# Second stage of an attention and expert kernel, written anew: unrolled slots per expert, gate one expert ahead, router on two batches

## The chip, the cores and the metric

The kernel runs on one core of one Trainium2 chip. The metric is the device time of one execution in microseconds; before the change its median over three runs is 1136.69 us (1135.84 to 1136.96).

## The reference

Sixteen batches of 512 tokens with 128 features. A layer of attention comes first, then a mixture of eight experts, in which a router keeps two experts per token; every expert is computed for every token, and the weights of the six others are zero.

```python
def ffn(x, gate_w, gate_up_proj, down_proj):          # x: layernorm of the first layer's output
    hidden = x.reshape(-1, 128)
    routing_weights = softmax(hidden @ gate_w.T)      # 8 experts
    topk_weights, topk_indices = top_k(routing_weights, 2)
    topk_weights = topk_weights / (sum(topk_weights) + 1e-9)
    routed = zeros(N, 8); routed[rows, topk_indices] = topk_weights
    routed = routed / (sum(routed) + 1e-9)
    gate_up = einsum('th,ehq->teq', hidden, gate_up_proj)      # fp32, 256 columns per expert
    gate, up = split(gate_up, 2, axis=-1)
    expert_outputs = einsum('teq,eqh->teh', silu(gate) * up, down_proj)
    return sum(expert_outputs * routed[:, :, None], axis=1)

x = x + attention(layernorm(x), w_qkv)
x = x + ffn(layernorm(x), gate_w, gate_up_proj, down_proj)
```

## The kernel before

The first stage does the attention of all sixteen batches and leaves its result in SBUF (x_all); it is not changed. The second stage starts behind it in a block of its own. It walks over the batches with a loop whose body holds three batches, the first and last ones unrolled; every engine has its own program, and semaphores tie them. Per expert, TensorE makes gate and up of 512 tokens as three fp32r products each (high and low parts), ScalarE applies Silu to gate, GpSimd multiplies by the routing weight, VectorE multiplies by up, and TensorE adds the down product, which is fp32 in two instructions, two experts later. Between the experts of a batch stand parts of other batches' work: the statistics, centring, transposes and logits of the batch after the next, the routing weights of the next, and the transposes and the residual sum of the one before. The routing weights go to DRAM and come back spread over the 128 partitions.

Of the kernel before, what the change touches and what calls it, by code (L numbers as in the profile page):

```python
# [4 lines left out]
FP32 = mybir.dt.float32  # L5
# [5 lines left out]


class Step:


    def __init__(self, number, passes, unroll, least, most, batches):
        self.number, self.passes, self.unroll = number, passes, unroll
        self.least, self.most, self.batches = least, most, batches
        self.slot = least % unroll

    def buffer(self, ahead):

        return (self.least + ahead) % self.unroll

    def loads(self, ahead):


        return self.passes * 16 + 16 * ((self.least + ahead) // self.unroll + 1)

    def has(self, ahead):  # L30

        first, last = self.least + ahead, self.most + ahead
        assert (0 <= first and last < self.batches) or first == last or last < 0 or first >= self.batches
        return 0 <= first and last < self.batches

    def count(self, per_batch, ahead, k):

        least = per_batch * (self.least + ahead) + k  # L40
        if self.least == self.most:
            return max(least, 0)
        assert least > 0
        return self.number * per_batch + (per_batch * ahead + k)


def walk(engine, before, unroll, loops, after, batches):

    for s in before:
        yield Step(s, 0, unroll, s, s, batches)  # L50
    first = before[-1] + 1
    with engine.Fori(0, loops) as i:
        for k in range(first, first + unroll):
            yield Step(i * unroll + k, i, unroll, k, k + (loops - 1) * unroll, batches)
    for s in after:
        yield Step(s, 0, unroll, s, s, batches)


def attention_moe_kernel(
# [13 lines left out]
    NT = S // 128  # L73
# [111 lines left out]
    route_scratch = nc.dram_tensor("route_scratch", (3, E, NT, 128), FP32, kind="Internal").ap()  # L185

    with ExitStack() as whole:
# [9 lines left out]
        stood = sem("stood")  # L197

# [7 lines left out]
        w_gate_hi = sb("w_gate_hi", [128, E], FP32R)  # L206
        w_gate_lo = sb("w_gate_lo", [128, E], FP32R)
        earlier = sb("earlier", [128, NT, E, E], FP32)

        ln_var = sb("ln_var", [128, NT], FP32)  # L210
        minus_half = sb("minus_half", [128, NT], FP32)

        with ExitStack() as one:
# [5 lines left out]
            ln_mv = sb("ln_mv", [128, 2, NT, 2], FP32, one)  # L219
            ln_rstd = sb("ln_rstd", [128, 2, NT], FP32, one)  # L220
# [189 lines left out]
            def _(pool):  # L410
# [20 lines left out]
                for g in range(BEGIN, END):  # L431
                    b = batch_at(g, T_STATS)
                    if b is not None:
# [3 lines left out]
                        nc.gpsimd.tensor_tensor(ln_rstd[:, b % 2], ln_var[:], minus_half[:], ALU.pow).then_inc(rstd_done, 1)  # L437
# [42 lines left out]
                    if g == 3 * UNITS:  # L480

                        pool.wait_ge(moe_weights_in, 16 * (2 * E + 1))
                        nc.gpsimd.tensor_copy(w_gu_hi[:], w_gu[:])
                        nc.gpsimd.tensor_copy(w_gate_hi[:], w_gate[:]).then_inc(w_hi_done, 1)
                        pool.wait_ge(w_hi_done, 1)
                        nc.gpsimd.tensor_tensor(w_gu_lo[:], w_gu[:], w_gu_hi[:].bitcast(FP32), ALU.subtract)
                        nc.gpsimd.tensor_tensor(w_gate_lo[:], w_gate[:], w_gate_hi[:].bitcast(FP32), ALU.subtract)
# [239 lines left out]

        with ExitStack() as two:  # L730
            RING = 3
            ln_stats = sb("ln_stats2", [128, NT, nc.vector.BN_STATS_DIM], FP32, two)
            ln_mv = sb("ln_mv2", [128, NT, 2], FP32, two)
            ln_rstd = sb("ln_rstd2", [128, NT], FP32, two)
            xn = sb("xn2", [128, NT, H], FP32, two)
            xnT_hi = sb("xnT2_hi", [128, RING, S], FP32R, two)
            xnT_lo = sb("xnT2_lo", [128, RING, S], FP32R, two)
            top = sb("top", [128, NT], FP32, two)
            prob = sb("prob", [128, NT, E], FP32, two)
            norm = sb("norm", [128, NT], FP32, two)  # L740
            beats = sb("beats", [128, NT, E, E], FP32, two)
            ties = sb("ties", [128, NT, E, E], FP32, two)
            rank = sb("rank", [128, NT, E], FP32, two)
            route = sb("route", [128, E, NT], FP32, two)
            routeT = sb("routeT", [E * NT, 128], FP32, two)
            route_all = sb("route_all", [128, RING, E, S], FP32, two)
            gate_act = sb("gate_act", [128, 2, S], FP32, two)
            gate_wgt = sb("gate_wgt", [128, 2, S], FP32, two)
            hidden = sb("hidden", [128, 3, S], FP32, two)
            yT = sb("yT", [128, S], FP32, two)  # L750
            out_sb = sb("out_sb", [128, RING, NT, H], FP32, two)
# [4 lines left out]
            xT_ps = ps("xT_ps", [128, S], FP32, two)  # L756
            route_ps = ps("route_ps", [128, 512], FP32, two)
            yt_ps = ps("yt_ps", [128, S], FP32, two)
            logits = route_ps[:, 0:NT * E].rearrange("p (t e) -> p t e", t=NT)
            routeT_ps = route_ps[0:E * NT, 128:256]  # L760
# [5 lines left out]
            rstd_done = sem("rstd2_done", two)  # L766
            xn_done = sem("xn2_done", two)
# [3 lines left out]
            logits_ready = sem("logits_ready", two)  # L771
            logits_shifted = sem("logits_shifted", two)
# [5 lines left out]
            route_in = [sem(f"route_in{i}", two) for i in range(RING)]  # L778
# [9 lines left out]
            stored = [sem(f"stored{i}", two) for i in range(RING)]  # L788

            LAG = 2  # L790
            AT_CENTRE, AT_XT2, AT_LOGITS, AT_ROUTE, AT_Y, AT_YT = 2, 4, 5, 3, 2, 3
            AT_WEIGHTS = 1
            LINKS_BEFORE = 9
            LINKS = 16
# [7 lines left out]
            def hidden_slot(st, ahead, e):  # L802

                return (((st.slot + ahead) % RING) * E + e) % 3

            @block.sync
            def _(sp):  # L810
                for i in range(RING):
                    sp.sem_inc(stored[i], 16)
                for st in steps2(sp):
                    p = st.slot
                    if st.has(-1):

                        o = (p + RING - 1) % RING
                        sp.wait_ge(out_done, st.count(1, -1, 2))
                        sp.sem_inc(stood, 1)
                        sp.dma_start(out_v[bass.ds(st.number - 1, 1)].rearrange("o p t h -> (o p) t h"),  # L820
                                     out_sb[:, o]).then_inc(stored[o], 16)
                    if st.has(1):
                        o = (p + 1) % RING
                        sp.wait_ge(routeT_done, st.count(1, 1, 1))
                        sp.dma_start(route_scratch[o].rearrange("e t p -> (e t) p"), routeT[:]).then_inc(route_written, 16)
                        sp.wait_ge(route_written, st.count(16, 1, 16))
                        sp.sem_inc(stood, 1)

                        sp.wait_ge(gate_wgt_done, st.count(E, -1, 1))
                        sp.dma_start(route_all[:, o].rearrange("p e s -> p (e s)"),  # L830
                                     route_scratch[o].rearrange("e t p -> (e t p)").partition_broadcast(128)
                                     ).then_inc(route_in[o], 16)
                for i in range(RING):

                    sp.wait_ge(stored[i], 16 + 16 * len(range(i, B, RING)))

            @block.gpsimd
            def _(pool):
                for st in steps2(pool):
                    p = st.slot  # L840
                    for e in range(E):
                        if st.has(0):

                            n = e % 2
                            if e == 0:
                                pool.wait_ge(route_in[st.buffer(0)], st.loads(0))
                            pool.wait_ge(gate_act_done, st.count(E, 0, e + 1))
                            pool.sem_inc(stood, 1)
                            pool.wait_ge(hidden_done, st.count(E, 0, e - 1))
                            pool.sem_inc(stood, 1)  # L850
                            nc.gpsimd.tensor_tensor(gate_wgt[:, n], gate_act[:, n], route_all[:, p, e],  # L851
                                                    ALU.mult).then_inc(gate_wgt_done, 1)
                        if e == 0 and st.has(2):
                            pool.wait_ge(mv_done, st.count(1, 2, 1))
                            pool.sem_inc(stood, 1)
                            pool.wait_ge(xn_done, st.count(1, 1, 1))
# [239 lines left out]
```

## Time and profile before

| | |
|---|---|
| median of three runs | 1136.69 us |
| the profiled execution, its own time | 1134.81 us |
| its span | 1133.0 us |
| granted TensorE clock, mean | 0.966 |
| PE busy | 1041.9 us (92%) |
| DVE busy | 903.7 us (80%) |
| ACT busy | 746.5 us (66%) |
| POOL busy | 407.0 us (36%) |

PE is TensorE's matrix products, PEld its weight loads, DVE VectorE, ACT ScalarE, POOL GpSimd, SP SyncE. The span runs from the first to the last instruction of the profiled execution. The second stage begins at about 750 us of it, so the busy shares above are mostly of the first. Products are pipelined, and an interval of PE may include time in which a product waited behind the one before; the distance between starts is the safer measure. A number such as L1019 is a line of the kernel.

### The profile page before, as it was taken

To read this page: it belongs to the slowest core of one execution; us is meant where nothing else is said; L and a number is where in the kernel's file an instruction comes from. 1 tells how busy PE (TensorE), PEld (TensorE's weight loads), DVE (VectorE), ACT (ScalarE), POOL (GpSimd) and SP (SyncE) were. 2 spreads that over 40 slices of the span, in tenths; PEclk is the share of its full clock that TensorE was granted. 3 is DMA by queue.
4 is the path that set the end of the run, shared out by engine and by line. 5 is a ranking of instruction groups with operands and counts; after the bars stand their busy time and mean duration, and the time that the engine had idled before them with its cause. 6 is when DMAs were issued, how large, how long until landed. Compare 5 with 4: busy or idle time off the path is not lost. (4 is left out here: it accounts for less than half of the span.)

```text
span 1133.0 us, 19274 instructions
## 1 busy us (share of the span) xinstructions
PE 1041.9 (92%) x6000; PEld 429.8 (38%) x6000; DVE 903.7 (80%) x1439; ACT 746.5 (66%) x1408; POOL 407.0 (36%) x473
## 2 busy tenths in 40 slices
PE   1699999999999999999999999847999999999998
PEld 1122222223223222222222222225656656665665
DVE  3899999899999999999999999326776667667752
ACT  1078888888888888888888888833333433343332
POOL 5222333433233232332332310003555455445544
PEclk7589999999999999999999999977999999999999
DMA  5354464253353452452552440003222322232231
GB/s 119 72 108 91 97 135 94 53 106 85 77 105 74 88 106 75 87 106 58 105 105 58 95 96 12 3 1 150 85 84 95 154 87 84 103 149 84 84 147 41
DMA packets 69891, 100.67 MB, mean 89 GB/s; under 512 B 9520, under 2 KB 61488, under 8 KB 67760
## 3 DMA queue, kind: packets, MB, share of 16 engines
q1 hardware_dynamic: 68944, 98.86, 34.5%
q8 instruction: 42, 0.69, 0.3%
q10 hardware_dynamic: 864, 0.79, 0.2%
q14 instruction: 41, 0.34, 0.1%
HBM read 69.47 MB, written 30.15 MB: 88 GB/s over the span
## 5 line engine op out<-in xcount | busy, mean ns | idle before, releaser
L528 DVE TENSOR_REDUCE neg_max<-pair_ps 128x2 f32<-128x1024 f32 x512 | 598.9, 1219 | 40.2 <-PE pair_ps L684 37.1
L627 ACT ACTIVATE probs<-ring_ps 128x512 f32<-128x512 f32 x1024 | 537.3, 603 | 82.0 <-PE ring_ps L697 69.3
L697 PE MATMUL ring_ps<-q_rows,k_rows 50*128 50x512 bf16 x1024 | 280.5, 385 | 4.7 <-ACT probs L627 2.3
L709 PE MATMUL pv_ps<-probs,v_ext 128*32 128x512 f32 x2048 | 272.9, 605 | 1.4 <-ACT ctxT L574 0.7
L684 PE MATMUL pair_ps<-k_rows,q_rows 48*128 48x512 bf16 x1024 | 230.6, 394 | 28.2 <-DMA k_rows<-k_scratch 15.0
L851 POOL TENSOR_TENSOR gate_wgt<-gate_act,route_all 128x512 f32<-128x512 f32 x128 | 165.4, 1300 | 135.6 <-ACT gate_act L1005 114.8
L697 PEld LDWEIGHTS ring_ps<-q_rows,k_rows 50*128 50x128 bf16 x1024 | 72.9, 93 | 274.4 <-ACT probs L627 211.5
L948 DVE TENSOR_TENSOR hidden<-up_ps,gate_wgt 128x512 f32<-128x512 f32 x128 | 88.2, 690 | 106.3 <-POOL gate_wgt L851 100.6
L1005 ACT ACTIVATE gate_act<-gate_ps 128x512 f32<-128x512 f32 x128 | 76.7, 599 | 132.3 <-PE gate_ps L1021 128.9
L1028 PE MATMUL y_ps<-hidden,w_down 128*128 128x512 f32 x256 | 130.5, 592 | 0.5 <-DVE hidden L948 0.5
L462 POOL CAST max_split<-neg_max 128x32 bf16<-128x32 f32 x32 | 6.7, 210 | 265.6 <-DVE neg_max L528 265.6
L684 PEld LDWEIGHTS pair_ps<-k_rows,q_rows 48*128 48x128 bf16 x1024 | 51.9, 94 | 130.6 <-DVE neg_max L528 66.9
L1019 PE MATMUL gate_ps<-xnT_hi,w_gu_hi 128*128 128x512 f32 x128 | 87.4, 683 | 0.0
L709 PEld LDWEIGHTS pv_ps<-probs,v_ext 128*32 128x32 f32 x2048 | 40.8, 108 | 76.5 <-issue 70.6
L1019 PE MATMUL up_ps<-xnT_hi,w_gu_hi 128*128 128x512 f32 x128 | 54.1, 423 | 16.8 <-DVE hidden L948 16.7
L1028 PEld LDWEIGHTS y_ps<-hidden,w_down 128*128 128x128 f32 x256 | 48.0, 188 | 13.1 <-DVE hidden L948 1.6
L1020 PE MATMUL up_ps<-xnT_lo,w_gu_hi 128*128 128x512 f32 x128 | 50.8, 397 | 0.0
L1020 PE MATMUL gate_ps<-xnT_lo,w_gu_hi 128*128 128x512 f32 x128 | 50.8, 397 | 0.0
L1021 PE MATMUL gate_ps<-xnT_hi,w_gu_lo 128*128 128x512 f32 x128 | 50.8, 397 | 0.0
L1021 PE MATMUL up_ps<-xnT_hi,w_gu_lo 128*128 128x512 f32 x128 | 50.6, 395 | 0.0
L435 POOL TENSOR_SCALAR ln_var<-ln_mv 128x4 f32<-128x4 f32 x16 | 3.7, 232 | 124.6 <-DVE ln_mv L503 124.6
L512 DVE RECIPROCAL inv_sum<-pair_ps 128x16 f32<-128x16 f32 x64 | 16.5, 258 | 39.5 <-PE pair_ps L671 35.0
(110 smaller groups left out, 1069.5 us busy)
## 6 DMA issues: line engine op xcount, KB each, us to landing
route_all<-route_scratch SPq DMA_DIRECT2D x16, 2048.0 KB, 7.1
q_scratch<-q_split SPq DMA_DIRECT2D x96, 128.0 KB, 2.4
q_rows<-q_scratch SPq DMA_DIRECT2D x64, 192.0 KB, 5.2
k_rows<-k_scratch SPq DMA_DIRECT2D x64, 192.0 KB, 6.1
k_scratch<-k_split SPq DMA_DIRECT2D x90, 128.0 KB, 2.4
xin<-n_L_attn_embeddings_dram SPq DMA_DIRECT2D x16, 256.0 KB, 8.8
x_all<-n_L_attn_embeddings_dram SPq DMA_DIRECT2D x16, 256.0 KB, 8.5
out_dram<-out_sb SPq DMA_DIRECT2D x16, 256.0 KB, 2.4
```

The costliest lines, as they stand in the source:

```text
L528: nc.vector.reduce_max(neg_max[:, half, :, pair, t], pair_of(("max", b, n)), AX.X, negate=True).then_inc(pair_taken, 1)
L627: nc.scalar.activation(probs[:, g % 2, k % GH], slot(("score", b, k)), ACT.Exp, scale=SCALE).then_inc(probs_done, 1)
L684: last = nc.tensor.matmul(pair_of(("max", b, n))[:, r], q_rows[b % 2][rows, half * HALF + pair, t * 128:(t + 1) * 128], k_rows[b % 2][rows ...
L697: nc.tensor.matmul(slot(("score", b, GH * u + j)), k_rows[b % 2][rows, pair, t * 128:(t + 1) * 128], q_rows[b % 2][rows, pair, :], start=T ...
L709: last = nc.tensor.matmul(pv_ps[32 * j:32 * j + 32, :], v_ext[b % 2][:, t, GH * grp + j], probs[:, u % 2, j], start=t == 0, stop=t == NT - 1)
L851: nc.gpsimd.tensor_tensor(gate_wgt[:, n], gate_act[:, n], route_all[:, p, e], ALU.mult).then_inc(gate_wgt_done, 1)
L948: nc.vector.tensor_tensor(hidden[:, hidden_slot(st, ahead, e)], up_ps[:, e % 2], gate_wgt[:, e % 2], ALU.mult).then_inc(hidden_done, 1)
L1005: nc.scalar.activation(gate_act[:, e % 2], gate_ps[:, e % 2], ACT.Silu).then_inc(gate_act_done, 1)
L1019: nc.tensor.matmul(where, w_gu_hi[:, e, columns], xnT_hi[:, p], start=True, stop=False)
L1020: nc.tensor.matmul(where, w_gu_hi[:, e, columns], xnT_lo[:, p], start=False, stop=False)
L1021: return nc.tensor.matmul(where, w_gu_lo[:, e, columns], xnT_hi[:, p], start=False, stop=True)
L1028: nc.tensor.matmul(y_ps[:], w_down[:, e], hidden[:, hidden_slot(st, ahead, e)], start=e == 0, stop=e == E - 1).then_inc(down_done, 1)
```

## The change

The second stage is one unrolled sequence of slots, one per expert (128 of them), with 40 slots ahead and 14 behind. In slot n TensorE makes the gate of expert n+1, the up of expert n and the down of expert n-2. The router works on groups of two batches; each of its steps has a slot of its own, given by the AT_ constants, and stands up to 40 slots before the group's first expert. The high and low parts of the router's weights are one operand of 16 columns, so a tile's logits take two products in place of three, and VectorE adds the two halves. Centring moves from VectorE to ScalarE as x * rstd + (-mean * rstd), whose bias GpSimd makes. The probabilities and the comparison tables lie in PSUM. The transposes of x and of y share one PSUM buffer. The normalised x has five buffers in place of three. The down product is as it was.

```diff
+            SLOTS = E * B
+            GROUP = 2
+            GT = GROUP * NT
+            XRING, RRING, HRING, ORING = 5, 3, 3, 3
+            SPAN = GROUP * E
+            FIRST = -40
+
+            AT_STATS, AT_MV = (-40, -37), (-39, -35)
+            AT_RSTD = -33
+            AT_CENTRE = ((-31, -30), (-29, -28))
+            AT_XT, AT_HI, AT_LO, AT_LOGITS = (-27, -24), (-26, -23), (-25, -22), (-24, -21)
+            AT_SHIFT, AT_EXP, AT_DIVIDE = -20, -19, -18
+            AT_RANK = ((-17, -16, -15), (-15, -14, -13))
+            AT_KEEP, AT_NORMAL, AT_ROUTE = -12, -11, -10
+            AT_ROUTET, AT_COPYT, AT_SPREAD = -9, -8, -7
+            AT_Y = 10
+            AT_YT, AT_OUT = (12, 19), (13, 20)
...
+            logits = route_ps[:, 0:GT * 2 * E].rearrange("p (t w e) -> p t w e", t=GT, w=2)
+            prob = route_ps[:, 128:128 + GT * E].rearrange("p (t e) -> p t e", t=GT)
+            beats = route_ps[:, 256:512].rearrange("p (t e f) -> p t e f", t=NT, e=E)
+            ties = rank_ps[:, 0:256].rearrange("p (t e f) -> p t e f", t=NT, e=E)
+            routeT_ps = rank_ps[0:GROUP * E * NT, 256:384]
...
+            turns = []
+            for n in slots():
+                turns += [("x", batch_in(n, AT_XT))] * (batch_in(n, AT_XT) is not None)
+                turns += [("y", batch_in(n, AT_YT))] * (batch_in(n, AT_YT) is not None)
+
+            def wait_turn(pe, job):
+
+                n = turns.index(job)
+                if n > 0:
+                    kind, b = turns[n - 1]
+                    pe.wait_ge(xnT_lo_done if kind == "x" else out_done, b + 1)
...
-            def steps2(engine):
-
-                return walk(engine, (-2, -1, 0), RING, (B - 4) // RING, range(B - 3, B + 1), B)
...
+                    j = group_at(n, AT_SPREAD)
+                    if j is not None:
+                        sp.wait_ge(routeT_done, j + 1)
+                        for b in range(GROUP * (j - 2), GROUP * (j - 1)):
+                            if b >= 0:
+                                sp.wait_ge(route_in[b % RRING], 16 * (b // RRING + 1))
+                        sp.dma_start(route_scratch[j % 2].rearrange("g e t p -> (g e t) p"), routeT[:]
+                                     ).then_inc(route_written, 16)
+                        sp.wait_ge(route_written, 16 * (j + 1))
+                        for b in range(GROUP * j, GROUP * (j + 1)):
+                            if b >= RRING:
+                                sp.wait_ge(gate_wgt_done, E * (b - RRING + 1))
+                                sp.wait_ge(route_in[b % RRING], 16 * (b // RRING))
+                            sp.dma_start(route_all[:, b % RRING].rearrange("p e s -> p (e s)"),
+                                         route_scratch[j % 2, b % GROUP].rearrange("e t p -> (e t) p").partition_broadcast(128)
+                                         ).then_inc(route_in[b % RRING], 16)
...
             @block.gpsimd
             def _(pool):
+                for n in slots():
+                    m = n + 1
+                    if 0 <= m < SLOTS:
+                        b, e = divmod(m, E)
+                        if e == 0:
+                            pool.wait_ge(route_in[b % RRING], 16 * (b // RRING + 1))
+                        pool.wait_ge(gate_act_done, m + 1)
+                        if m >= 2:
+                            pool.wait_ge(hidden_done, m - 1)
+                        nc.gpsimd.tensor_tensor(gate_wgt[:, m % 2], gate_act[:, m % 2], route_all[:, b % RRING, e],
+                                                ALU.mult).then_inc(gate_wgt_done, 1)
+                    j = group_at(n, AT_RSTD)
+                    if j is not None:
+                        pool.wait_ge(mv_done, GROUP * (j + 1))
+                        if j >= 2:
+                            pool.wait_ge(xn_done, GROUP * (j - 1))
+                        nc.gpsimd.tensor_scalar(ln_var[:], ln_mv[:, j % 2, :, 1], LN_EPS, None, ALU.add).then_inc(var_done, 1)
+                        nc.gpsimd.tensor_scalar(ln_neg[:], ln_mv[:, j % 2, :, 0], -1.0, None, ALU.mult).then_inc(var_done, 1)
+                        pool.wait_ge(var_done, 2 * (j + 1))
+                        nc.gpsimd.tensor_tensor(ln_rstd[:, j % 2], ln_var[:], minus_half[:], ALU.pow).then_inc(rstd_done, 1)
+                        pool.wait_ge(rstd_done, j + 1)
+                        nc.gpsimd.tensor_tensor(ln_bias[:, j % 2], ln_neg[:], ln_rstd[:, j % 2], ALU.mult).then_inc(bias_done, 1)
...
+                def softmax_shift(j):
+                    dve.wait_ge(logits_ready, GROUP * (j + 1))
+                    link(nc.vector.tensor_copy(rank[:], logits[:, :, 1]))
+                    nc.vector.tensor_tensor(prob, logits[:, :, 0], rank[:], ALU.add).then_inc(logits_summed, 1)
+                    dve.wait_ge(logits_summed, j + 1)
+                    link(nc.vector.reduce_max(top[:], prob, AX.X))
+                    nc.vector.tensor_tensor(prob, prob, spread(top), ALU.subtract).then_inc(logits_shifted, 1)
+
+                def softmax_divide(j):
+                    dve.wait_ge(exp_done, j + 1)
+                    link(nc.vector.reduce_sum(norm[:], prob, AX.X))
+                    link(nc.vector.reciprocal(norm[:], norm[:]))
+                    link(nc.vector.tensor_tensor(prob_sb[:], prob, spread(norm), ALU.mult))
+                    link(nc.vector.tensor_copy(prob, prob_sb[:]))
+
+                def compare(h, step):
+                    mine = prob_sb[:, h * NT:(h + 1) * NT].unsqueeze(3).to_broadcast([128, NT, E, E])
+                    other = prob[:, h * NT:(h + 1) * NT].unsqueeze(2).to_broadcast([128, NT, E, E])
+                    if step == 0:
+                        nc.vector.tensor_tensor(beats, other, mine, ALU.is_gt)
+                        link(nc.vector.tensor_tensor(ties, other, mine, ALU.is_equal))
+                    if step == 1:
+                        link(nc.vector.tensor_tensor(ties_sb[:], ties, earlier[:], ALU.mult))
+                        link(nc.vector.tensor_tensor(beats, beats, ties_sb[:], ALU.add))
+                    if step == 2:
+                        link(nc.vector.reduce_sum(rank[:, h * NT:(h + 1) * NT], beats, AX.X))
+
+                def keep_two():
+                    link(nc.vector.scalar_tensor_tensor(out=prob, in0=rank[:], scalar=1.5, in1=prob,
+                                                        op0=ALU.is_lt, op1=ALU.mult))
+                    link(nc.vector.reduce_sum(norm[:], prob, AX.X))
+                    link(nc.vector.tensor_scalar(norm[:], norm[:], TOP_EPS, None, ALU.add))
+
+                def normalise_weights():
+                    link(nc.vector.reciprocal(norm[:], norm[:]))
+                    link(nc.vector.tensor_tensor(prob, prob, spread(norm), ALU.mult))
+                    link(nc.vector.reduce_sum(norm[:], prob, AX.X))
+
+                def make_route(j):
+                    link(nc.vector.tensor_scalar(norm[:], norm[:], TOP_EPS, None, ALU.add))
+                    link(nc.vector.reciprocal(norm[:], norm[:]))
+                    if j > 0:
+                        dve.wait_ge(routeT_ready, j)
+                    for h in range(GROUP):
+                        ts = slice(h * NT, (h + 1) * NT)
+                        last = nc.vector.tensor_tensor(route[:, h].rearrange("p e t -> p t e"), prob[:, ts],
+                                                       norm[:, ts].unsqueeze(2).to_broadcast([128, NT, E]), ALU.mult)
+                    last.then_inc(route_done, 1)
...
+                for n in slots():
+                    if batch_in(n, AT_STATS) is not None:
+                        stats(batch_in(n, AT_STATS))
+                    if batch_in(n, AT_MV) is not None:
+                        mean_var(batch_in(n, AT_MV))
+                    if batch_in(n, AT_LO) is not None:
+                        low_part(batch_in(n, AT_LO))
+                    if group_at(n, AT_SHIFT) is not None:
+                        softmax_shift(group_at(n, AT_SHIFT))
+                    if group_at(n, AT_DIVIDE) is not None:
+                        softmax_divide(group_at(n, AT_DIVIDE))
+                    for h in range(GROUP):
+                        for step in range(3):
+                            if group_at(n, AT_RANK[h][step]) is not None:
+                                compare(h, step)
+                    if group_at(n, AT_KEEP) is not None:
+                        keep_two()
+                    if group_at(n, AT_NORMAL) is not None:
+                        normalise_weights()
+                    if group_at(n, AT_ROUTE) is not None:
+                        make_route(group_at(n, AT_ROUTE))
+                    if batch_in(n, AT_OUT) is not None:
+                        add_rest(batch_in(n, AT_OUT))
...
+                    if 0 <= n < SLOTS:
+                        dve.wait_ge(gate_wgt_done, n + 1)
+                        dve.wait_ge(up_ready, n + 1)
+                        if n >= HRING:
+                            dve.wait_ge(down_done, n - HRING + 1)
+                        nc.vector.tensor_tensor(hidden[:, n % HRING], up_ps[:, n % 2], gate_wgt[:, n % 2],
                                                 ALU.mult).then_inc(hidden_done, 1)
...
+                for n in slots():
+                    b, rest = divmod(n - AT_Y, E)
+                    if rest == 0 and 0 <= b < B:
+                        act.wait_ge(down_done, E * (b + 1))
+                        if b > 0:
+                            act.wait_ge(yt_ready, b)
+                        nc.scalar.copy(yT[:], y_ps[:]).then_inc(yT_done, 1)
+                    m = n + 1
+                    if 0 <= m < SLOTS:
+                        act.wait_ge(gate_ready, m + 1)
+                        if m >= 2:
+                            act.wait_ge(gate_wgt_done, m - 1)
+                        nc.scalar.activation(gate_act[:, m % 2], gate_ps[:, m % 2], ACT.Silu).then_inc(gate_act_done, 1)
+                    for h in range(GROUP):
+                        for part in range(2):
+                            j = group_at(n, AT_CENTRE[h][part])
+                            if j is not None:
+                                b = GROUP * j + h
+                                act.wait_ge(bias_done, j + 1)
+                                if b >= GROUP:
+                                    act.wait_ge(xT_ready, b - GROUP + 1)
+                                for t in (2 * part, 2 * part + 1):
+                                    k = h * NT + t
+                                    last = nc.scalar.activation(xn[:, h, t], tiles_of(b)[t], ACT.Identity,
+                                                                bias=ln_bias[:, j % 2, k:k + 1],
+                                                                scale=ln_rstd[:, j % 2, k:k + 1])
+                                if part == 1:
+                                    last.then_inc(xn_done, 1)
+                    b = batch_in(n, AT_HI)
+                    if b is not None:
+                        act.wait_ge(xT_ready, b + 1)
+                        if b >= XRING:
+                            act.wait_ge(up_ready, E * (b - XRING + 1))
+                        nc.scalar.copy(xnT_hi[:, b % XRING], turn_ps[:]).then_inc(xnT_hi_done, 1)
+                    j = group_at(n, AT_EXP)
+                    if j is not None:
+                        act.wait_ge(logits_shifted, j + 1)
+                        nc.scalar.activation(prob, prob, ACT.Exp).then_inc(exp_done, 1)
+                    j = group_at(n, AT_COPYT)
+                    if j is not None:
+                        act.wait_ge(routeT_ready, j + 1)
+                        if j > 0:
+                            act.wait_ge(route_written, 16 * j)
+                        nc.scalar.copy(routeT[:], routeT_ps).then_inc(routeT_done, 1)
...
+                def make_logits(b):
+                    j, h = divmod(b, GROUP)
+                    pe.wait_ge(xnT_lo_done, b + 1)
+                    if j > 0:
+                        pe.wait_ge(logits_summed, j)
+                    for t in range(NT):
+                        tokens = slice(t * 128, (t + 1) * 128)
+                        where = logits[:, h * NT + t].rearrange("p w e -> p (w e)")
+                        nc.tensor.matmul(where, xnT_hi[:, b % XRING, tokens], w_gate_parts[:].rearrange("k w e -> k (w e)"),
+                                         start=True, stop=False)
+                        last = nc.tensor.matmul(where, xnT_lo[:, b % XRING, tokens],
+                                                w_gate_parts[:].rearrange("k w e -> k (w e)"), start=False, stop=True)
+                    last.then_inc(logits_ready, 1)
+
+                def turn_y(b):
+                    pe.wait_ge(yT_done, b + 1)
+                    wait_turn(pe, ("y", b))
+                    for t in range(NT):
+                        last = nc.tensor.transpose(turn_ps[:, t * 128:(t + 1) * 128], yT[:, t * 128:(t + 1) * 128], ident[:])
+                    last.then_inc(yt_ready, 1)
...
+                for n in slots():
+                    if batch_in(n, AT_LOGITS) is not None:
+                        make_logits(batch_in(n, AT_LOGITS))
+                    if batch_in(n, AT_XT) is not None:
+                        turn_x(batch_in(n, AT_XT))
+                    j = group_at(n, AT_ROUTET)
+                    if j is not None:
+                        pe.wait_ge(route_done, j + 1)
+                        if j > 0:
+                            pe.wait_ge(routeT_done, j)
+                        nc.tensor.transpose(routeT_ps, route[:].rearrange("p g e t -> p (g e t)"), ident[:]).then_inc(routeT_ready, 1)
+                    if batch_in(n, AT_YT) is not None:
+                        turn_y(batch_in(n, AT_YT))
+                    m = n + 1
+                    if 0 <= m < SLOTS:
+                        b, e = divmod(m, E)
+                        if m >= 2:
+                            pe.wait_ge(gate_act_done, m - 1)
                         if e == 0:
-                            pe.wait_ge(yT_done, st.count(1, ahead - 1, 1))
-                        nc.tensor.matmul(y_ps[:], w_down[:, e], hidden[:, hidden_slot(st, ahead, e)], start=e == 0,
+                            pe.wait_ge(xnT_lo_done, b + 1)
+                        project(gate_ps[:, m % 2], b, e, slice(0, H)).then_inc(gate_ready, 1)
+                    if 0 <= n < SLOTS:
+                        b, e = divmod(n, E)
+                        if n >= 2:
+                            pe.wait_ge(hidden_done, n - 1)
+                        project(up_ps[:, n % 2], b, e, slice(H, 2 * H)).then_inc(up_ready, 1)
+                    m = n - 2
+                    if 0 <= m < SLOTS:
+                        b, e = divmod(m, E)
+                        pe.wait_ge(hidden_done, m + 1)
+                        if e == 0 and b > 0:
+                            pe.wait_ge(yT_done, b)
+                        nc.tensor.matmul(y_ps[:], w_down[:, e], hidden[:, m % HRING], start=e == 0,
                                          stop=e == E - 1).then_inc(down_done, 1)
...
-                        if st.has(0):
-                            pe.wait_ge(gate_act_done, st.count(E, 0, e - 1))
-                            project(gate_ps[:, e % 2], e, slice(0, H)).then_inc(gate_ready, 1)
-                            pe.wait_ge(hidden_done, st.count(E, 0, e - 1))
-                            project(up_ps[:, e % 2], e, slice(H, 2 * H)).then_inc(up_ready, 1)
-                        if e < LAG and st.has(-1):
-                            down(-1, E - LAG + e)
-                        if e >= LAG and st.has(0):
-                            down(0, e - LAG)
 
 
```

## Rows read from the trace of the kernel before

**Rows 1.** Timeline, start of the second stage: start us, duration us, engine, line, operation.

```profile
750.61 0.87 DVE L881 BATCH_NORM_STATS2 ln_stats<-x_all 128x6 f32<-128x128 f32 x4 [1.84 <-PEq L213]
...
773.71 0.77 PE L1019 MATMUL gate_ps<-xnT_hi,w_gu_hi 128*128 128x512 f32 x1
...
776.94 1.29 POOL L851 TENSOR_TENSOR gate_wgt<-gate_act,route_all 128x512 f32<-128x512 f32 x1 [9.54 <-DMA route_all<-route_scratch]
```

**Rows 2.** Timeline of the steady part, logits and one undisturbed expert.

```profile
944.49 0.57 PE L1044 MATMUL route_ps<-w_gate_hi,xnT_hi 128*128 128x8 f32 x1
...
946.15 0.48 PE L1019 MATMUL gate_ps<-xnT_hi,w_gu_hi 128*128 128x512 f32 x1
...
948.08 0.80 PE L1019 MATMUL gate_ps<-xnT_hi,w_gu_hi 128*128 128x512 f32 x1
...
950.34 0.80 PE L1019 MATMUL gate_ps<-xnT_hi,w_gu_hi 128*128 128x512 f32 x1
```

**Rows 3.** Groups of 825 to 1133 us: shapes, count, busy, mean ns, idle before.

```profile
L1019 PEld LDWEIGHTS up_ps<-xnT_hi,w_gu_hi 128*128 128x128 f32 x110 | 20.6, 187 | 26.1 <-DVE hidden L948 22.3
```

More of the change, by code:

```diff
@@ L10 @@
 AX = mybir.AxisListType
[L13 to L56, printed above, removed]
 def attention_moe_kernel(
@@ L219, in attention_moe_kernel @@
             ln_mv = sb("ln_mv", [128, 2, NT, 2], FP32, one)
+            ln_var = sb("ln_var", [128, NT], FP32, one)
             ln_rstd = sb("ln_rstd", [128, 2, NT], FP32, one)
@@ new lines, in attention_moe_kernel @@
+            AT_Y = 10
+            AT_YT, AT_OUT = (12, 19), (13, 20)
+            ln_stats = sb("ln_stats2", [128, GT, nc.vector.BN_STATS_DIM], FP32, two)
+            ln_mv = sb("ln_mv2", [128, 2, GT, 2], FP32, two)
+            ln_var = sb("ln_var2", [128, GT], FP32, two)
+            ln_rstd = sb("ln_rstd2", [128, 2, GT], FP32, two)
+            ln_neg = sb("ln_neg2", [128, GT], FP32, two)
+            ln_bias = sb("ln_bias2", [128, 2, GT], FP32, two)
+            xn = sb("xn2", [128, GROUP, NT, H], FP32, two)
@@ new lines, in attention_moe_kernel @@
+            xnT_hi = sb("xnT2_hi", [128, XRING, S], FP32R, two)
+            xnT_lo = sb("xnT2_lo", [128, XRING, S], FP32R, two)
+            top = sb("top", [128, GT], FP32, two)
+            norm = sb("norm", [128, GT], FP32, two)
+            rank = sb("rank", [128, GT, E], FP32, two)
+            prob_sb = sb("prob_sb", [128, GT, E], FP32, two)
+            ties_sb = sb("ties_sb", [128, NT, E, E], FP32, two)
+            route = sb("route", [128, GROUP, E, NT], FP32, two)
+            routeT = sb("routeT", [GROUP * E * NT, 128], FP32, two)
@@ L747, in attention_moe_kernel @@
+            route_all = sb("route_all", [128, RRING, E, S], FP32, two)
             gate_act = sb("gate_act", [128, 2, S], FP32, two)
             gate_wgt = sb("gate_wgt", [128, 2, S], FP32, two)
-            hidden = sb("hidden", [128, 3, S], FP32, two)
+            hidden = sb("hidden", [128, HRING, S], FP32, two)
             yT = sb("yT", [128, S], FP32, two)
-            out_sb = sb("out_sb", [128, RING, NT, H], FP32, two)
+            out_sb = sb("out_sb", [128, ORING, NT, H], FP32, two)
@@ L766, in attention_moe_kernel @@
             rstd_done = sem("rstd2_done", two)
+            bias_done = sem("bias2_done", two)
             xn_done = sem("xn2_done", two)
@@ L771, in attention_moe_kernel @@
             logits_ready = sem("logits_ready", two)
+            logits_summed = sem("logits_summed", two)
             logits_shifted = sem("logits_shifted", two)
@@ L777, in attention_moe_kernel @@
             route_written = sem("route_written", two)
-            route_in = [sem(f"route_in{i}", two) for i in range(RING)]
+            route_in = [sem(f"route_in{i}", two) for i in range(RRING)]
             gate_ready = sem("gate_ready", two)
@@ L787, in attention_moe_kernel @@
             out_done = sem("out_done", two)
[L788 to L794, printed above, removed]
-            block = two.enter_context(nc.Block())
-            def steps2(engine):
-                return walk(engine, (-2, -1, 0), RING, (B - 4) // RING, range(B - 3, B + 1), B)
-            def hidden_slot(st, ahead, e):
-                return (((st.slot + ahead) % RING) * E + e) % 3
+            stored = [sem(f"stored{i}", two) for i in range(ORING)]
@@ new lines, in attention_moe_kernel, with group_at, batch_in, slots @@
+            block = two.enter_context(nc.Block())
+            def group_at(n, offset):
+                j, rest = divmod(n - offset, SPAN)
+                return j if rest == 0 and 0 <= j < B // GROUP else None
+            def batch_in(n, offsets):
+                for h, offset in enumerate(offsets):
+                    if group_at(n, offset) is not None:
+                        return GROUP * group_at(n, offset) + h
+                return None
+            def slots():
+                return range(FIRST, SLOTS + 14)
@@ new lines, in tiles_of @@
+            def tiles_of(b):
+                return [x_all[:, b * S + t * H:b * S + (t + 1) * H] for t in range(NT)]
+            turns = []
[7 more added lines that the diff above has]
+                    pe.wait_ge(xnT_lo_done if kind == "x" else out_done, b + 1)
@@ L837, in _ @@
+                for i in range(ORING):
+                    sp.wait_ge(stored[i], 16 * len(range(i, B, ORING)))
             @block.gpsimd
             def _(pool):
-                for st in steps2(pool):
-                    p = st.slot
-                    for e in range(E):
-                        if st.has(0):
[L844 to L856, printed above, removed]
-                            pool.sem_inc(stood, 1)
-                            nc.gpsimd.tensor_scalar(ln_var[:], ln_mv[:, :, 1], LN_EPS, None, ALU.add).then_inc(var_done, 1)
-                            pool.wait_ge(var_done, st.count(1, 2, 1))
-                            pool.sem_inc(stood, 1)
-                            nc.gpsimd.tensor_tensor(ln_rstd[:], ln_var[:], minus_half[:], ALU.pow).then_inc(rstd_done, 1)
@@ new lines, in _, with link, spread, stats @@
+                links = [0]
+                def link(instruction):
+                    instruction.then_inc(dve_link, 1)
+                    links[0] += 1
+                    dve.wait_ge(dve_link, links[0])
+                def spread(v):
+                    return v[:].unsqueeze(2).to_broadcast([128, GT, E])
+                def stats(b):
+                    for t, tile in enumerate(tiles_of(b)):
+                        last = nc.vector.bn_stats(ln_stats[:, b % GROUP * NT + t], tile)
+                    last.then_inc(stats_done, 1)
@@ new lines, in mean_var, with low_part @@
+                def mean_var(b):
+                    j, h = divmod(b, GROUP)
+                    dve.wait_ge(stats_done, b + 1)
+                    if j >= 2:
+                        dve.wait_ge(xn_done, GROUP * (j - 1))
+                    for t in range(h * NT, (h + 1) * NT):
+                        last = nc.vector.bn_aggr(ln_mv[:, j % 2, t], ln_stats[:, t])
+                    last.then_inc(mv_done, 1)
+                def low_part(b):
+                    dve.wait_ge(xnT_hi_done, b + 1)
+                    nc.vector.tensor_tensor(xnT_lo[:, b % XRING], turn_ps[:], xnT_hi[:, b % XRING].bitcast(FP32),
+                                            ALU.subtract).then_inc(xnT_lo_done, 1)
@@ new lines, in project, with turn_x @@
+                def project(where, b, e, columns):
+                    x_hi, x_lo = xnT_hi[:, b % XRING], xnT_lo[:, b % XRING]
+                    nc.tensor.matmul(where, w_gu_hi[:, e, columns], x_hi, start=True, stop=False)
+                    nc.tensor.matmul(where, w_gu_hi[:, e, columns], x_lo, start=False, stop=False)
+                    return nc.tensor.matmul(where, w_gu_lo[:, e, columns], x_hi, start=False, stop=True)
+                def turn_x(b):
+                    pe.wait_ge(xn_done, b + 1)
+                    wait_turn(pe, ("x", b))
+                    for t in range(NT):
+                        last = nc.tensor.transpose(turn_ps[:, t * 128:(t + 1) * 128], xn[:, b % GROUP, t], ident[:])
+                    last.then_inc(xT_ready, 1)
```

233 lines of the change are left out of this document (23 added, 210 removed).

## The prediction

> The change acts on the second stage alone. It begins at 750.61 us with the statistics of batch 0, the first expert product starts at 773.71 and the first routed gate at 776.94 [rows 1]. From there TensorE bounds it: where nothing is in the way one expert takes 950.34 - 948.08 = 2.26 us [rows 2], and 128 of them 289 us. The span ends at 1133.0, so the stretch from the first expert on is 359 us. About 70 us of it are the tail, transposes, logits and waits.
>
> What goes. TensorE waited 26.1 us for the weight load of the up product, 22.3 of it for VectorE's hidden [rows 3]. Gates that run one expert ahead take ScalarE and GpSimd out of that chain, centring leaves VectorE, and the exponential's table is loaded once for two batches; I expect 24 us of these waits to go. The logits of one batch hold TensorE from 944.49 to 946.15, 1.66 us, with twelve products [rows 2]; eight should take about 0.6 us less, 8 us over 14 batches. Two more batches have their transposes and logits done before the first expert, some 4 us less in the steady part. Sum: 36 us.
>
> What comes. The first group prepares two batches before anything is routed, and the next group's statistics, transposes and logits stand in program order before the first expert. The 26 us from 750.61 to 776.94 [rows 1] grow by about half of the one-batch chain less what overlaps: 8 to 10 us, all on the path. Small new waits, of TensorE for the shared transpose buffer and for the route, cost some 2 us more.
>
> Net 36 - 9 - 2 = 25 us less than 1136.7: 1112 us.
>
> Strongest way to the other side: VectorE still comes late with hidden, because its softmax operations grew with two batches and contend with GpSimd, so that nearly all of the 26 us stay, while the start grows by 16 us and loses what the logits give: 1141 us.
>
> I expect 1112 us, 8 times in 10 between 1102 and 1123. Chances: faster 0.90, within 0.2% 0.04, slower 0.06.

## The result, and the profile after

The changed kernel takes 1107.08 us in the median of four runs (1105.07 to 1108.45), the kernel before 1136.73 us (1135.84 to 1136.96): ratio 0.9739, 95% interval 0.9722 to 0.9756. The profiled execution took 1105.07 us with a span of 1103.3 us and a mean granted clock of 0.962.

Timeline of the changed kernel: the start of its second stage, answering to [rows 1].

```profile
750.42 0.87 DVE L865 BATCH_NORM_STATS2 ln_stats<-x_all 128x6 f32<-128x128 f32 x4 [1.75 <-PEq L163]
...
781.71 0.77 PE L1021 MATMUL gate_ps<-xnT_hi,w_gu_hi 128*128 128x512 f32 x1
...
785.97 1.28 POOL L836 TENSOR_TENSOR gate_wgt<-gate_act,route_all 128x512 f32<-128x512 f32 x1 [15.79 <-DMA route_all<-route_scratch]
```

The same view in the steady part, answering to [rows 2]: one batch's logits, and one expert.

```profile
930.38 0.57 PE L1040 MATMUL route_ps<-w_gate_parts,xnT_hi 128*128 128x16 f32 x1
...
931.59 0.48 PE L1021 MATMUL gate_ps<-xnT_hi,w_gu_hi 128*128 128x512 f32 x1
...
943.01 0.80 PE L1021 MATMUL gate_ps<-xnT_hi,w_gu_hi 128*128 128x512 f32 x1
...
945.27 0.80 PE L1021 MATMUL gate_ps<-xnT_hi,w_gu_hi 128*128 128x512 f32 x1
```

Groups of the changed kernel from 795 to 1103 us, answering to [rows 3], and VectorE's hidden beside it.

```profile
L966 DVE TENSOR_TENSOR hidden<-up_ps,gate_wgt 128x512 f32<-128x512 f32 x124 | 85.8, 692 | 135.4 <-PE up_ps L1023 90.5 <-issue 32.1 <-PE y_ps L1085 5.8
...
L1021 PEld LDWEIGHTS up_ps<-xnT_hi,w_gu_hi 128*128 128x128 f32 x123 | 23.1, 188 | 5.8 <-issue 0.2
```

An expert costs the same 2.26 us. The weight load of the up product no longer waits for hidden: the relation is turned round, and VectorE now waits for TensorE. A batch's logits hold TensorE for 931.59 - 930.38 = 1.21 us in place of 1.66. The first expert comes 31.3 us after the stage's first instruction in place of 23.1, the first routed gate 35.6 us in place of 26.3.

The distances between the starts of successive gates show where TensorE stood still; the first line of each kernel is from a batch's first gate on, worked out from the timelines:

```
before,  929.91: 2.36 3.96 3.64 2.69 3.59 1.93 2.26 2.26 = 22.7   (with the loop's jump)
before,  952.60: 2.37 3.56 3.59 2.70 3.60 1.94 2.25 2.26 = 22.3
changed, 900.94: 2.26 2.26 2.26 3.02 1.94 3.03 1.94 2.69 = 19.4
changed, 920.34: 3.56 1.94 2.27 3.48 2.71 1.93 2.26 2.26 = 20.4
```

What stands over 2.26 in the changed kernel is work: transposes, logits, the route. In the kernel before the second and third distance hold waits. The kernel before with the lead and the tables in PSUM, where next to nothing waits (last experiment below), has 2.26 and 3.11 us where the kernel before has 3.56 and 3.59: about 1.3 us per batch are lost ahead of an up product and 0.5 us ahead of the route's transpose.

### The profile page after: what moved, and what is told of

It reads as the page before. It is cut to its first block and busy times, and to the rows that moved or that the text cites. A ratio compares the mean times of both kernels' runs of the same rounds, so it can differ in the third digit from the quotient of the medians.

```text
span 1103.3 us, 18023 instructions
## 1 busy us (share of the span) xinstructions
PE 1030.2 (93%) x5928; PEld 428.8 (39%) x5928; DVE 841.0 (76%) x1295; ACT 743.9 (67%) x1440; POOL 403.6 (37%) x473
## 5 line engine op out<-in xcount | busy, mean ns | idle before, releaser
L1021 PE MATMUL up_ps<-xnT_hi,w_gu_hi 128*128 128x512 f32 x128 | 51.3, 401 | 1.2 <-DVE hidden L966 1.2
L393 POOL TENSOR_SCALAR xn<-xin,ln_mv,ln_rstd 128x128 f32<-128x128 f32 x60 | 46.9, 795 | 1.6
```

Of the source, the lines that this page charges most:

```text
L1021: nc.tensor.matmul(where, w_gu_hi[:, e, columns], x_hi, start=True, stop=False)
```

## What held TensorE in the kernel before

Timeline of the kernel before, VectorE, GpSimd and the product that waits, around the change from one batch to the next.

```profile
930.27 0.69 DVE L948 TENSOR_TENSOR hidden<-up_ps,gate_wgt 128x512 f32<-128x512 f32 x1 [1.17 <-POOL gate_wgt L851]
930.88 0.90 DVE L924 TENSOR_TENSOR beats<-beats,ties 128x256 f32<-128x256 f32 x1
...
932.26 1.28 DVE L926 SCALAR_TENSOR_TENSOR prob<-rank,prob 128x32 f32<-128x32 f32 x1
...
934.22 0.69 DVE L948 TENSOR_TENSOR hidden<-up_ps,gate_wgt 128x512 f32<-128x512 f32 x1 [0.67 <-DVE prob L926]
```

```profile
928.76 2.73 POOL L851 TENSOR_TENSOR gate_wgt<-gate_act,route_all 128x512 f32<-128x512 f32 x2 [2.17 <-ACT gate_act L1005]
932.22 1.27 POOL L851 TENSOR_TENSOR gate_wgt<-gate_act,route_all 128x512 f32<-128x512 f32 x1 [0.73 <-ACT gate_act L1005]
```

```profile
934.96 0.19 PEld L1019 LDWEIGHTS up_ps<-xnT_hi,w_gu_hi 128*128 128x128 f32 x1 [1.87 <-DVE hidden L948]
934.96 0.50 PE L1019 MATMUL up_ps<-xnT_hi,w_gu_hi 128*128 128x512 f32 x1 [1.43 <-DVE hidden L948]
```

Two things come together. Hidden of one expert starts late because it waits for GpSimd's weighted gate; and the side work behind it is long, because two of its operations, all of whose tensors lie in SBUF, end only just behind GpSimd's running product. L924 takes 0.90 us where it took 0.43 in the stage's quiet start, and ends 0.29 us behind the product that ends at 931.49. L926 takes 1.28 us where it took 0.19, and ends 0.05 us behind the product that ends at 933.49. The next hidden, whose weighted gate has been there since 931.49, starts at 934.22, and the up product waits for it. The route (L940) is stretched in the same way, 0.92 to 0.99 us for 0.22, and TensorE waits for it too.

Groups of the kernel before, VectorE, 825 to 1090 us, and one line of its waits in the same window (who waits, for whom, us in total, times, longest):

```profile
L948 DVE TENSOR_TENSOR hidden<-up_ps,gate_wgt 128x512 f32<-128x512 f32 x94 | 64.8, 690 | 72.8 <-POOL gate_wgt L851 67.9 <-DVE prob L926 4.4
L926 DVE SCALAR_TENSOR_TENSOR prob<-rank,prob 128x32 f32<-128x32 f32 x12 | 15.1, 1259 | 0.4
L940 DVE TENSOR_TENSOR route<-prob,norm 128x32 f32<-128x32 f32 x12 | 10.9, 907 | 0.7
L924 DVE TENSOR_TENSOR beats<-beats,ties 128x256 f32<-128x256 f32 x12 | 10.7, 891 | 0.0
```

```profile
PEld route_ps L1051 <- DVE route L940: 12.8, 12, 1.2
```

## The experiments

Each was timed against the kernel before on the same chip. Since the second stage begins between 750.4 and 753.8 us in the eight profiles though the first stage is the same, the profiles are compared by the length of the second stage, from its first statistics to the end of the span: 382.4 us in the kernel before, 352.9 in the changed one.

| kernel | median us | ratio to before (95%) | second stage us |
|---|---|---|---|
| changed, lead taken away | 1115.91 | 0.9835 (0.9813 to 0.9857) | 362.0 |
| changed, tables in SBUF | 1108.12 | 0.9762 (0.9740 to 0.9784) | 353.5 |
| changed, both taken back | 1118.87 | 0.9864 (0.9836 to 0.9892) | 364.4 |
| before, tables in PSUM | 1115.00 | 0.9833 (0.9812 to 0.9853) | 360.3 |
| before, lead | 1112.07 | 0.9786 (0.9769 to 0.9803) | 357.4 |
| before, lead and tables in PSUM | 1107.32 | 0.9742 (0.9719 to 0.9765) | 352.3 |

The kernel before took 1134.39 us beside the first four and 1136.60 beside the last two.

### Changed kernel, lead taken away (a_no_lead)

```diff
-                    m = n + 1
+                    m = n
```

on GpSimd, ScalarE and TensorE.

> The changed kernel with the lead taken away: TensorE, ScalarE and GpSimd work on the gate of expert n in slot n, right ahead of the up of expert n, as the kernel before did; all else stays. Theory 1: what held TensorE up in the kernel before was VectorE, whose side work stood in front of hidden while the weighted gate had long been there; then the lead is not needed and this takes 1105 to 1112 us, with less than 5 us of waits of the up product for hidden. Rival (the forecast's reason): the lead took ScalarE and GpSimd out of the chain; then 20 us or more of the 28 us of waits come back, 1127 us or more.

1115.91 us: between the two. By the second stage (362.0 against 352.9 us) the lead is worth 9 us in the new program. Waits of this kernel from 825 to 1090 us (who waits, for whom, us in total, times, longest):

```profile
PEld turn_ps L1029 <- issue: 10.6, 5, 2.1
...
PE turn_ps L1029 <- DVE out_sb L935: 6.6, 5, 1.3
...
PEld up_ps L1021 <- DVE hidden L966: 2.8, 5, 0.6
```

Hidden comes later without the lead, the residual sum (out_sb) stands before one, and the transposes of x wait for the buffer that they share with y: one distance of each group of two batches is 4.53 us where 3.03 is work, another 3.42 where 3.02 is.

### Changed kernel, tables in SBUF (b_tables_in_sbuf)

```diff
-            prob = route_ps[:, 128:128 + GT * E].rearrange("p (t e) -> p t e", t=GT)
+            prob = sb("prob", [128, GT, E], FP32, two)[:]
-            beats = route_ps[:, 256:512].rearrange("p (t e f) -> p t e f", t=NT, e=E)
-            ties = rank_ps[:, 0:256].rearrange("p (t e f) -> p t e f", t=NT, e=E)
+            beats = sb("beats", [128, NT, E, E], FP32, two)[:]
+            ties = sb("ties", [128, NT, E, E], FP32, two)[:]
```

> The changed kernel with the probabilities and the two comparison tables in SBUF in place of PSUM; lead, slots and everything else stay. Theory 1a: in the kernel before, VectorE's operations with all operands in SBUF ended only when GpSimd's running product ended (0.84 to 1.29 us where 0.19 to 0.43 would do); here the same should be seen again, some 0.5 to 1 us each, but one such piece per slot fits into the slack, and the time is 1107 to 1112 us. Theory 1b: the place of the tables alone is what removed the waits; then 20 us or more come back, 1127 us or more. If GpSimd is not the reason, the operations stay at 0.2 to 0.45 us.

1108.12 us: in the steady part no wait of TensorE is back, and its batches take 19.4 and 20.4 us as in the changed kernel; the first batch takes 0.7 us more. Groups of this kernel, VectorE, 825 to 1090 us:

```profile
L904 DVE TENSOR_TENSOR ties_sb<-ties,earlier 128x256 f32<-128x256 f32 x12 | 9.9, 827 | 0.0
L905 DVE TENSOR_TENSOR beats<-beats,ties_sb 128x256 f32<-128x256 f32 x12 | 9.9, 827 | 0.4
L910 DVE SCALAR_TENSOR_TENSOR prob<-rank,prob 128x64 f32<-128x64 f32 x6 | 3.3, 543 | 0.0
```

The stretching is back (827 ns in the mean, L905 either 0.42 or 1.39 us; the same two operations with a PSUM operand took 415 and 432 in the changed kernel), and it costs nothing: with the lead there is room for it.

### Changed kernel, both taken back (c_no_lead_in_sbuf)

Both edits above together.

> The changed kernel with both taken back: no lead, and the tables in SBUF; slots, groups of two, centring on ScalarE stay. Theory 1 with spread side work as the main cause: still 1107 to 1117 us. If lead and PSUM each suffice alone, but one of them is needed: each of the two other runs is near 1107 us and this one is 1125 us or more.

1118.87 us: neither. The rest of the new program (slots, groups of two, centring on ScalarE) keeps 15.5 us of gain by itself. In the steady part two batches take 41.7 us, where the changed kernel takes 39.8: about 1.0 us of waits per batch, in the kernel before 1.9. So the rest of the program does away with about half of the steady waits without the lead and without PSUM tables. The two batches take 41.7 us as well with the lead alone taken away; the place of the tables shows only in the first and in a late batch (22.65 against 21.04 us, 19.49 against 18.65), 2.4 us of second stage, and the intervals of these two runs overlap.

### Kernel before, tables in PSUM (d_before_in_psum)

```diff
-            prob = sb("prob", [128, NT, E], FP32, two)
+            prob_sb = sb("prob_sb", [128, NT, E], FP32, two)
+            prob = route_ps[:, 64:64 + NT * E].rearrange("p (t e) -> p t e", t=NT)
-            beats = sb("beats", [128, NT, E, E], FP32, two)
+            beats = route_ps[:, 256:512].rearrange("p (t e f) -> p t e f", t=NT, e=E)
...
-                        link(nc.vector.tensor_tensor(prob[:], prob[:], spread(norm), ALU.mult))
+                        link(nc.vector.tensor_tensor(prob_sb[:], prob, spread(norm), ALU.mult))
+                        link(nc.vector.tensor_copy(prob, prob_sb[:]))
```

> The kernel before with one part of the change alone: the probabilities and the table of greater-than results lie in PSUM (one more copy of 0.2 us per batch, as the change has it); order, loop, single batches and no lead stay. If the operations that were stretched beside GpSimd (0.90, 1.28 and 0.98 us per batch) are the cause of TensorE's late hidden and late route, they shrink to 0.43, 0.22 and 0.25 us, the waits of nearly 2 us per batch go, and the time is 1108 to 1118 us. If the order of the side work is the cause, it stays above 1128 us.

1115.00 us, as expected. A batch takes 20.7 us in place of 22.3. Groups of this kernel, VectorE, 825 to 1090 us:

```profile
L922 DVE TENSOR_TENSOR ties<-ties,earlier 128x256 f32<-128x256 f32 x12 | 16.4, 1370 | 0.4
L926 DVE TENSOR_TENSOR route_ps<-route_ps,ties 128x256 f32<-128x256 f32 x12 | 5.1, 423 | 0.0
L942 DVE TENSOR_TENSOR route<-route_ps,norm 128x32 f32<-128x32 f32 x13 | 2.8, 216 | 0.7
L928 DVE SCALAR_TENSOR_TENSOR route_ps<-rank,route_ps 128x32 f32<-128x32 f32 x12 | 2.3, 196 | 0.4
```

The three operations that were stretched and now have an input in PSUM are short, although GpSimd's product still runs beside two of them (L926 and L942). The one that is still all in SBUF, 425 ns in the kernel before, now meets GpSimd's product and takes 1370. Some 0.3 us of waits per batch stay (20.68 against the 20.35 us of the last experiment).

### Kernel before, lead (e_before_lead)

The same on ScalarE and GpSimd as here on TensorE:

```diff
-                        if st.has(0):
-                            pe.wait_ge(gate_act_done, st.count(E, 0, e - 1))
-                            project(gate_ps[:, e % 2], e, slice(0, H)).then_inc(gate_ready, 1)
+                        ahead, k = divmod(e + 1, E)
+                        if st.has(ahead):
+                            pe.wait_ge(gate_act_done, st.count(E, ahead, k - 1))
+                            project(gate_ps[:, k % 2], k, slice(0, H), ahead).then_inc(gate_ready, 1)
+                        if st.has(0):
```

> The kernel before with the other part of the change alone: the gate of the next expert (at the last expert, of the next batch's first) is made one expert ahead by TensorE, ScalarE and GpSimd; loop, single batches, order of the side work and tables in SBUF stay. Theory 2: the stretched side work of VectorE only hurts because hidden starts it late, since each hidden waits for GpSimd's weighted gate (89 us in all); with the gate ahead hidden runs as soon as up is there, about 1 us earlier per expert, and the side work has room. Then most of the nearly 2 us of waits per batch go although the operations beside GpSimd stay long, and the time is 1108 to 1120 us. Rival (theory 1 pure, the stretching itself sets the wait whatever the lead): hidden still stands behind a stretched block of 2.7 us at each change of batch, and the time stays above 1127 us.

1112.07 us: the lead alone gives 24.5 us, and the rival falls. Groups of this kernel, VectorE, 825 to 1090 us:

```profile
L949 DVE TENSOR_TENSOR hidden<-up_ps,gate_wgt 128x512 f32<-128x512 f32 x104 | 71.3, 686 | 31.0 <-PE up_ps L1024 22.4 <-DVE prob L927 2.7 <-POOL gate_wgt L852 2.4
...
L925 DVE TENSOR_TENSOR beats<-beats,ties 128x256 f32<-128x256 f32 x12 | 12.3, 1026 | 0.0
L941 DVE TENSOR_TENSOR route<-prob,norm 128x32 f32<-128x32 f32 x13 | 12.1, 930 | 0.7
L927 DVE SCALAR_TENSOR_TENSOR prob<-rank,prob 128x32 f32<-128x32 f32 x12 | 10.4, 871 | 0.4
```

The three operations are about as stretched as in the kernel before (2.83 us together, there 3.06), but hidden waits for GpSimd 2.4 us in all, in the kernel before 67.9. What stays is the wait for the stretched route:

```profile
PEld route_ps L1054 <- DVE route L941: 11.0, 13, 1.2
```

### Kernel before, lead and tables in PSUM (f_before_lead_psum)

Both edits together.

> The kernel before with both small parts: the gate one expert ahead, and probabilities and greater-than table in PSUM; loop, single batches, twelve products for the logits stay. If lead and PSUM are together what removed the waits, a batch takes 8 x 2.26 us plus 2.25 us of logits and transposes, 20.3 us, and with the old short start the time is 1105 to 1110 us, at most 3 us above the changed kernel. If the slots of the side work or centring on ScalarE are needed too, it stays 1113 us or more, near the run with PSUM alone.

1107.32 us, as expected, and the time of the changed kernel. Every batch takes 20.35 us, also the one with the loop's jump.

## Why the prediction was right, and where its terms were off

- **The time.** Forecast 1112 us with 1102 to 1123; measured 1107.08 us. The gain was 29.7 us where 25 were forecast. The direction was right, and so was the mechanism as far as it went: TensorE's waits for VectorE went, and the lead does away with them. Two other things in the change do the same, and the forecast gave the tables in PSUM no part and the spread side work no price.
- **The main cause: TensorE no longer waits for VectorE; about 31 us of such waits went.** The forecast gave this to the gate that runs one expert ahead (the lead). The lead alone, put into the kernel before, took the time from 1136.60 to 1112.07 us (ratio 0.9786, 0.9769 to 0.9803). The idle time of VectorE's hidden (the product of up and weighted gate) behind GpSimd's weighted gate fell from 67.9 to 2.4 us (825 to 1090 us). So the lead is enough for most of the gain. In the changed kernel it is not needed for all of it: with the lead alone taken out the second stage is 9 us longer (1115.91 us), because the other parts of the program do some of the same work.
- **What the forecast missed: a second cure for the same waits.** It gave the place of the router's tables no part. In the kernel before, moving the probabilities and one comparison table from SBUF to PSUM, with no lead, gave 1134.39 to 1115.00 us. The gains do not add: 24.5 and 19.4 us singly, 29.3 together (1107.32 us). VectorE's late hidden came from a late start and from stretched side work ahead of it; either cure makes room. In the changed kernel the lead makes the second one idle: with the tables put back into SBUF it took 1108.12 us.
- **And a third, which no run takes apart.** With both the lead and the PSUM tables taken out of the changed kernel, only 11.6 us of the second stage come back (364.5 against 352.9 us; 1118.87 us), not 31. Some 19 us of the waits, an estimate from these two figures, are gone through the rest of the program: side work spread over slots, groups of two, centring on ScalarE. Which of them does it is not shown.
- **The waits were sized too small: 24 us forecast, 31 gone.** The kernel before with lead and PSUM tables does the same work, but for the gate's place and one small copy: from the first gate to the last it takes 318.0 us, the kernel before 349.1. That is 31 us, 0.7 of them only because its last gate starts earlier before the end. The forecast took its 24 us from the 26.1 us that one weight load waited from 825 us on. The first two batches end before that and lose 5.4 us (44.4 against 39.0); behind them 25.7 went. That 24 comes so near to this is in part luck. The load's idle time is longer than TensorE's standstill (1.87 against 1.43 us in one case), and TensorE's wait for the stretched route, about 0.5 us per batch, is not in it.
- **The exponential's table and centring** were named as helpers: ScalarE loads the table, 1.28 us, once for two batches, and VectorE is rid of the centring. Beside the lead and the PSUM tables neither is needed: the kernel before with these two keeps both as they were and takes the same time as the changed one. Whether they are part of the third cure is open.
- **Logits and the moved preparation** were forecast at 12 us: eight products in place of twelve per batch, 8 us, and two batches prepared ahead of the first expert, 4 us. From the first gate to the last the changed kernel takes 310.7 us, the kernel before with lead and PSUM tables 318.0: 7.3 us. Eight products hold TensorE 1.21 us, twelve 1.66, which is 0.45 less and not 0.6: the products behind the first start 0.11 us apart in both kernels, the second 0.42 to 0.43 us behind the first, and that start stays.
- **The longer start** was forecast at 8 to 10 us. The first expert comes 8.2 us later after the stage's begin, the first routed gate 9.2: right. It takes back all of the 7.3 us, which is why the kernel with two small edits is as fast as the one written anew (second stage 352.3 and 352.9 us).
- **New waits of 2 us** for the shared transpose buffer and the route did not come. Without the lead the first kind does: the transposes of x then stand 1.5 us per two batches. The tail is 0.7 us longer from the last gate on.
- **The feared other side**, 1141 us through side work grown by groups of two that contends with GpSimd, did not come. The contention is real, but the tables lie in PSUM; and even with them in SBUF, where two operations took 827 ns in place of 415 and 432, the changed kernel took 1108.12 us.

The sum, from the profiles of the changed kernel and the kernel before: 38.4 us less between first and last gate, 8.2 more before, 0.7 more behind: 29.5 us of second stage. What the slots, the groups of two and centring on ScalarE are each worth was not tried; all together, with the logits' eight products and the longer start, without lead and with tables in SBUF, they gave 15.5 us (1134.39 to 1118.87).

## What to carry to other kernels

When an engine waits for another's late result, look at what made that result late from both sides: when it could start, and what stood in front of it. One stage of software pipelining on the slow side chain and a shorter side operation can be two cures of one wait, and side work spread out evenly can be a third; measure each alone before adding their gains or rewriting a program for them. Batching two units of preparation saves steady work but lengthens the start, and over sixteen batches the two came out even here.

## What the runs showed of the hardware that was not expected

VectorE operations of 32 to 256 columns with two input tensors in SBUF, started while a two-input product of GpSimd ran (1.3 us each), ended only behind it: 0.05 to 0.07 us behind with 32 columns, 0.28 us behind with 256. So 0.19 became 1.28 us, and 0.42 became 1.37. One that had started 0.08 us ahead of the product (L920 of the kernel before, at 928.68 us) took its usual 0.42 us, and the product 1.48 in place of 1.28. Operations with one input in PSUM stayed at 0.22 and 0.42 us beside the same product, and hidden, which has one input in PSUM, took 0.69 us in all kernels. The Trainium skill says the like in "GPSIMD Engine Reference", section 1, Specifications: GpSimd's SBUF interfaces are shared with VectorE, with contention for instructions with two SBUF inputs or in a two-port mode. The traces agree and give the size here: the 32-column operation in L926 of the kernel before, which keeps a token's two experts, took 0.85 us with 0.80 us of the product left and 1.29 us with 1.24 us left. A slowdown by a fixed share would not follow the rest of the product so.

The loop's jump costs TensorE 0.42 us per pass where VectorE is late (22.7 against 22.3 us per batch). The time is lost on VectorE: between L926 and the next hidden it stands 0.66 to 0.70 us at a jump and 0.29 us at the loop's other changes of batch. Where VectorE is early, with lead and PSUM tables, the jump costs nothing (20.35 us for every batch), and unrolling by itself would have had nothing to give there.
